# A graph layer's 256 x 2048 product in plain fp32 instead of three rounded products

### Which function is being tuned?

```python
for l in range(n_layers):
    W = jnp.einsum('rb,bio->rio', coeffs[l], bases[l])
    h = jnp.einsum('ni,rio->rno', x, W)
    msg = h[edge_type, src] * deg_inv[dst][:, None]
    agg = jax.ops.segment_sum(msg, dst, num_segments=num_nodes)
    x_new = agg + x @ self_loops[l]
    if l < n_layers - 1:
        x_new = jax.nn.relu(x_new)
    x = x_new
```

### What was edited?

The first layer's `multiply` takes the turned rows in fp32 and the weights themselves: one product in place of three. The rounded and rest parts of rows and weights, and the instructions that made them, are gone. The rows of the table get a buffer of their own in place of that of the weights, which are read until the end of the layer.

```diff
-        rows = wr
-        whigh = s.sb("whigh", [P, H2, R * D], F32R)
-        wlow = s.sb("wlow", [P, H2, R * D], F32R)
-        high = s.sb("high", [P, 2, H2, P], F32R)
-        low = s.sb("low", [P, 2, H2, P], F32R)
+        rows = s.sb("rows", [P, 2, R * D])
...
-            def low_part(k):
-                reach(eng, high_ok)
-                V.tensor_tensor(low[:, k, :, :], x1T[:, k, :, :], high[:, k, :, :],
-                                ALU.subtract).then_inc(low_ok, 1)
-
...
-                if b == 0:
-                    for h in range(H2):
-                        eng.wait_ge(split_ok, h + 1)
-                        ins = V.tensor_tensor(wlow[:, h, :], wr[:, h, :], whigh[:, h, :], ALU.subtract)
-                    ins.then_inc(split_ok, 1)
...
             def multiply(b):
                 k = b % 2
-                reach(eng, low_ok)
+                eng.wait_ge(x1T_ok, b + 1)
                 if b:
                     eng.wait_ge(rows_ok, b)
-                x, w = (high[:, k, :, :], low[:, k, :, :]), (whigh, wlow)
                 for n in range(NC):
                     for h in range(H2):
-                        for i, j in ((0, 0), (0, 1), (1, 0)):
-                            mm = nc.tensor.matmul(pm[:, n, 0:CW], x[i][:, h, :], w[j][:, h, n * CW:(n + 1) * CW],
-                                                  start=(h == i + j == 0), stop=(h == H2 - 1 and i == 1))
+                        mm = nc.tensor.matmul(pm[:, n, 0:CW], x1T[:, k, h, :], wr[:, h, n * CW:(n + 1) * CW],
+                                              start=(h == 0), stop=(h == H2 - 1))
                     mm.then_inc(chunk_ok, 1)
...
-            def high_part(b, k):
+            def turned(b, k):
...
                 nc.scalar.copy(x1T[:, k, :, :], pT.rearrange("p (h n) -> p h n", h=H2)).then_inc(x1T_ok, 1)
-                reach(eng, x1T_ok)
-                nc.scalar.copy(high[:, k, :, :], x1T[:, k, :, :]).then_inc(high_ok, 1)
 
             def keep(b, k):
+                eng.wait_ge(x1T_ok, b + 1)
                 eng.dma_start(g.x1T[ds(b * P, P), :], x1T[:, k, :, :].rearrange("p h n -> p (h n)")).then_inc(kept[k], 16)
...
-            for h in range(H2):
-                nc.scalar.copy(whigh[:, h, :], wr[:, h, :]).then_inc(split_ok, 1)
```

More of the change, by code:

```diff
@@ L602, in gnn_first @@
         kv_in, zrow_ok, zeroed = (s.sem(n) for n in ("kv_in", "zrow_ok", "zeroed"))
-        xn_ok, xT_ps, high_ok, low_ok, split_ok = (s.sem(n) for n in ("xn_ok", "xT_ps", "high_ok", "low_ok", "split_ok"))
+        xn_ok, xT_ps = (s.sem(n) for n in ("xn_ok", "xT_ps"))
         chunk_ok, half_ok, rows_ok = (s.sem(n) for n in ("chunk_ok", "half_ok", "rows_ok"))
@@ L676, in step @@
                 if prev:
-                    low_part(1 - k)
                     keys(1 - k)
@@ L680, in step @@
                 front(k)
-                if b == NB - 1:
-                    low_part(k)
             eng.sem_inc(p_free, 1)
@@ L760, in step @@
                     outer(1 - k)
-                if b == 1:
-                    eng.wait_ge(split_ok, H2 + 1)
                 if b < NB - 1:
@@ L812, in step @@
                 if prev:
-                    high_part(b - 1, 1 - k)
+                    turned(b - 1, 1 - k)
                 else:
@@ L819, in step @@
                 if b == NB - 1:
-                    high_part(b, k)
+                    turned(b, k)
                     keep(b, k)
```

### What does the profiler show before the change?

The page is one execution under the profiler, slowest core; times in us unless marked ns, Lnnn a source line. Parts: engine busy times, 40 slices in busy tenths (PEclk is TensorE's granted clock), DMA queues, the critical chain, the costliest instruction groups (busy, mean ns, idle before and its releaser), DMA issues. The chain is left out here.

```text
span 2580.7 us, 37745 instructions
## 1 busy us (share of the span) xinstructions
PE 2146.0 (83%) x9529; PEld 1617.9 (63%) x9532; DVE 1070.8 (41%) x3122; ACT 639.0 (25%) x1391; POOL 1638.5 (63%) x1712
## 2 busy tenths in 40 slices
PE   5999978999999999999997777777778777776297
PEld 1878856676666766676765565655656556655075
DVE  1768814333333333333332444444444444444144
ACT  4545531121111211121212122222222222210054
POOL 0000037777777777777765777777777777775766
PEclk8999989999999999999998999899998999998598
DMA  9666444555555555555553444434343444342462
GB/s 236 235 214 244 196 167 149 170 180 177 180 171 171 177 180 169 170 171 170 188 161 123 116 118 119 116 117 117 116 120 115 117 117 116 116 119 84 155 198 81
DMA packets 159888, 397.24 MB, mean 154 GB/s; under 512 B 34927, under 2 KB 92242, under 8 KB 145933
## 3 DMA queue, kind: packets, MB, share of 16 engines
q0 software_dynamic: 81648, 219.65, 29.1%
q10 hardware_dynamic: 35772, 124.12, 12.7%
q1 hardware_dynamic: 42337, 51.93, 7.2%
HBM read 260.70 MB, written 138.94 MB: 155 GB/s over the span
## 5 line engine op out<-in xcount | busy, mean ns | idle before, releaser
L516 POOL DMA_INDIRECT gnn_ring<-table,g_idx x1564 | 1503.7, 961 | 703.7 <-issue 473.1
L559 PE MATMUL gnn_pagg<-gnn_ring,gnn_oh 128*128 x3904 | 1051.6, 416 | 300.0 <-PEq L50 254.3
L559 PEld LDWEIGHTS gnn_pagg<-gnn_ring,gnn_oh 128*128 128x128 f32 x3904 | 742.4, 202 | 571.9 <-issue 463.5
L543 DVE TENSOR_TENSOR gnn_oh<-gnn_col,g_dst 128x256 f32<-128x256 f32 x976 | 408.1, 426 | 1010.5 <-DVEq L50 1009.1
L801 ACT COPY second_wr<-gnn_pm 128x512 f32<-128x512 f32 x196 | 115.2, 588 | 758.0 <-PE gnn_pm L745 758.0
L1081 ACT ACTIVATE gnn_qe<-gnn_pq,gnn_bq 128x128 f32<-128x128 f32 x98 | 36.0, 368 | 709.8 <-PE gnn_pq L1049 694.2
L403 PE MATMUL pre_psum<-pre_whigh,pre_high 128*128 128x512 f32 x392 | 159.5, 407 | 13.9 <-DVE pre_low L310 8.4
L337 DVE SCALAR_TENSOR_TENSOR second_wr<-pre_bs,pre_cr,second_wr 128x512 f32<-128x512 f32 x232 | 159.3, 746 | 2.8
L745 PE MATMUL gnn_pm<-gnn_whigh,gnn_high 128*128 128x512 f32 x392 | 157.3, 401 | 0.8 <-ACT second_wr L801 0.8
L403 PE MATMUL pre_psum<-pre_whigh,pre_low 128*128 128x512 f32 x392 | 155.0, 395 | 0.0
L403 PE MATMUL pre_psum<-pre_wlow,pre_high 128*128 128x512 f32 x392 | 154.6, 394 | 0.0
(11 more groups left out here) (177 smaller groups left out, 2146.7 us busy)
## 6 DMA issues: line engine op xcount, KB each, us to landing
table<-pre_rows ACTq DMA_DIRECT2D x49, 1024.0 KB, 4.8
table<-second_wr ACTq DMA_DIRECT2D x48, 1024.0 KB
gnn_ring<-table,g_idx POOLq DMA_INDIRECT x1564, 2.8
bucket<-gnn_zrow SPq DMA_DIRECT2D x16, 650.0 KB, 4.3
g_xT<-bucket SPq DMA_DIRECT2D x20, 520.0 KB, 5.0
pre_bs<-in_L_gnn_bases SPq DMA_DIRECT2D x32, 240.0 KB, 7.4
pre_bs<-in_L_gnn_bases SPq DMA_DIRECT2D x30, 256.0 KB, 7.1
x1T<-gnn_x1T ACTq DMA_DIRECT2D x49, 128.0 KB, 4.2
```

Of the source, the lines that this page charges most:

```text
L516: eng.indirect_dma_start(self.ring[:, q % RG, t, 0:D], None, self.g.table[self.l][:, :], bass.IndirectOffsetOnAxis(ap=self.g.idx[:, at:at ...
L543: self.nc.vector.tensor_tensor(self.oh[:, h, :, :], self.col[:, :].unsqueeze(1).to_broadcast([P, n, P]), self.g.dst[:, ds(q * TPG + h * n, ...
L559: mm = nc.tensor.matmul(pagg[:, k, 0:self.width], self.oh[:, h, i, :], self.ring[:, ds(q & (RG - 1), 1), t, 0:self.width].rearrange("p o n ...
```

### How long did it take before?

| | |
|---|---|
| median of 3 runs | 2581.74 us |
| profiled execution, own time | 2582.51 us |
| its span | 2580.7 us |
| TensorE products busy | 2146.0 us (83%) |
| VectorE busy | 1070.8 us (41%) |
| ScalarE busy | 639.0 us (25%) |
| GpSimd busy | 1638.5 us (63%) |
| granted TensorE clock, mean | 0.934 of full speed |

### What did the forecast say?

The prediction took the first layer to turn from gather-bound to TensorE-bound: 80 us of added work less 50 us swallowed by waits gives 30 us, so 2582 + 30 = 2612 us, between 2597 and 2632 us.

### Faster or slower?

The kernel now needs 0.79% more time.

The changed kernel takes 2601.02 us (median) against 2580.32 us for the kernel before, measured beside it: a ratio of 1.0079, with a 95% interval of 1.0069 to 1.0090. It is 20.7 us slower. Forecast were 30 us more, 2612 us on a base of 2582 us, and the range of 2597 to 2632 us holds the time. One execution of the changed kernel took 4331.92 us; it is left out of the ratio, and nothing here explains it.

A forecast was written before the change was run, and what follows sets the result against it.

The forecast's parts named there:

- the layer was paced by the gathers, with TensorE just under them: First layer: 782 gathers, one each 1.26 us, set about 20.1 us per 128-node block; TensorE's own work is a little less.
- the waits are slack which swallows added work first: First layer: TensorE's waits for gathered rows, 56 us, would absorb 50 us of the added 80 us.
- 6 us of waits that can't be filled: First layer's start: some 6 us of the 56 us slack lie before the first gathered rows have come.
- eight fp32 products cost 1.6 us a block more, 80 us in all: First layer's products: eight fp32 at 0.90 us each, 7.2 us, replace 24 taking 5.57 us, in each of 49 blocks.
- the clock stood at 0.99 and a busier TensorE could win nothing back: TensorE in the first layer: the granted clock is already 0.99, so more work on it brings no gain.
- the casts and subtractions were worth about nothing: Removed steps on ScalarE and VectorE, which are busy 158 and 283 us of 800: worth about nothing.
- The sum: Whole kernel: 80 us of added TensorE work less 50 us swallowed by waits, 2582 + 30 = 2612 us.
- The layer turned to being bound by TensorE: First layer: would stop waiting for gathers and be bound by TensorE, ending about 30 us later.
- The forecast's own 20.5 us a block: First layer's block time once TensorE bounds it: 20.5 us instead of 20.1.

### Why was the prediction right, and where its sum was not?

The main cause of the measured 20.7 us is TensorE's own added work, the part of it that exceeded the slack left by the gathers. With six rounded products more in each block of the kernel before, and no part of the change, the kernel took 2604.4 us against 2601.0 us for the change; with two of the eight fp32 products of a block left out, the changed kernel took 2580.6 us, as the kernel before.

**That the layer was paced by the gathers, with TensorE just under them: right.** With one rounded product in place of three in the kernel before, 176 us of work less, the kernel was only 3.7 us faster, at 2576.5 us, and GpSimd started its gathers at the same pace (632 in 800 us, against 635).

**That the waits are slack which swallows added work first: right.** Two more rounded products in a block of the kernel before, 22 us in all, cost about 3 us, and the waits fell from 56 to 41 us. In the change they fell by 40 us; forecast were 50, with 6 us of waits that can't be filled. Left are 16 us, of which 12 lie in the first two blocks, when the first rows have only begun to arrive.

**That eight fp32 products cost 1.6 us a block more, 80 us in all: too much.** This is the term that was mis-sized most. The price came from the projection, two fp32 products in 1.80 us, times four: 7.2 us. But the changed block took 6.86 us, 0.429 us a record. In the projection too only the first of the four records took longer, 0.51 us from start to start, and the other three 0.43 us. The products rose by 1.30 us a block; the key products ahead of them took 0.08 us more to hand over (0.45 us where it was 0.37).
**That the clock stood at 0.99 and a busier TensorE could win nothing back: wrong, by 7 to 12 us.** The 0.99 was a mean over 800 us that hid short drops behind the waits. This is the kernel before, TensorE's timeline and then two windows of it (columns: us, then busy time of TensorE, weight loads, VectorE, ScalarE and GpSimd, granted clock, DMA share, GB/s):

```profile
458.07 6.28 PE L559 MATMUL gnn_pagg<-gnn_ring,gnn_oh 128*128 x24 [0.15 <-issue]
467.28 3.27 PE L559 MATMUL gnn_pagg<-gnn_ring,gnn_oh 128*128 x8 [2.93 <-PEq L50]
470.35 0.21 PE L566 MATMUL gnn_pagg<-g_zero 128*128 128x2 bf16 x1
470.42 2.37 PE L724 MATMUL gnn_pk<-gnn_wkv,g_xT 128*128 128x512 f32 x4
...
1011.61 2.00 PE L559 MATMUL gnn_pagg<-gnn_ring,gnn_oh 128*128 x8 [2.95 <-PEq L50]
```

```profile
466.00:471.00 5.00, 3.72 (x10) 2.83 (x11) 0.32 (x2) 0.00 (x0) 3.78 (x4) 0.68 0.44 127
460.00:465.00 5.00, 4.06 (x17) 2.81 (x16) 2.11 (x6) 0.00 (x0) 3.78 (x5) 1.00 0.80 251
```

After a wait of 2.93 us, eight records of the sum took 3.27 us where others take 2.00, and the projection's four took 2.21 us to the next start instead of 1.80; the mean granted clock of these 5 us was 0.68, between the levels of 1.2 and 2.4 GHz. Not every such wait is followed by a drop: after one of 2.95 us, at 1011.61, the eight records took 2.00 us. With most waits gone most drops went too: the sums without their waits took 509.9 us instead of 516.9, and the clock's mean from 500 to 1300 us is 1.00. The 7 us are the net of two things. The records themselves took 12 us less (485 against 497 us), but where a wait goes a pause of up to 0.15 us mostly stays, and these pauses came to 5 us more. The Trainium skill ("TensorE: Matmul & The Clock Gate", HAM oscillation) describes the same pattern, a wait for data that sends the next work off at the lower clock; the rows at 467.28 us agree, those at 1011.61 us don't show it.

**That the casts and subtractions were worth about nothing: right.** With those of the rows put back on both engines the changed kernel took 2599.5 us, against 2601.0 without them. Those of the weights, done once, were not put back.

**The sum.** Forecast: 80 less 50, 30 us. Measured in the layer: 68.6 of work, less 40.3 of waits, less 7.0 in the sums themselves, less 0.2, about 21 us. Two errors of about 10 us on opposite sides, in the work and in the swallowed waits, nearly cancel, which is luck; the clock makes most of the rest. The layer turned to being bound by TensorE as forecast: a block with five groups of gathered tiles takes 20.63 us, with no wait, where the gathers would allow about 20.1. The forecast's own 20.5 us a block doesn't fit its sum: 0.4 us in each of 49 blocks are 20 us, and 30 us would be 20.7 us a block.

### What carries over to other kernels?

Where two engines run at nearly the same pace, take the added work less the waits that it can fill, and price the waits as slack only after asking when in the stage they lie. A few repeated products that are overwritten measure that slack directly: two a block were nearly free here, six cost 24 us. The unit price of a long run of equal instructions is best not scaled up from a short run, since the dearer first record (0.51 us against 0.43 in the projection here) is then counted several times.

### What did the runs show of the hardware?

- A product of 512 columns in fp32 is two records of 0.429 us; of the rounded type, one of 0.227 us. Three rounded products are 21% cheaper than one in fp32 (0.68 against 0.858 us).
- Waits of TensorE for gathered rows can cost more than their own length. In the kernel with one rounded product in place of three, where they came to 193 us, the clock's mean was 0.94, the sums without their waits took 538 us instead of 510, and the projections, the same instructions in both, 101.8 us instead of 88.2 in the changed kernel.
- GpSimd starts a gather of 128 rows every 1.26 us on average, whatever TensorE does: 632 to 635 in 800 us in all kernels.
